# Two expert stages: tiles of 256 rows replaced by tiles of two 128-row chunks and nine tiles of one chunk, in which the rows stand and the weights move

**Profile.** How to read it: one execution, slowest core, us unless ns; L and a number is a source line. 1 busy time by engine, 2 the same in 40 slices (tenths; PEclk the granted TensorE clock), 3 DMA queues, 4 the chain that set the end, 5 groups by cost and what they waited for, 6 DMA issues and landing times. The chain is left out here.

```text
span 4231.9 us, 68425 instructions
## 1 busy us (share of the span) xinstructions
PE 3955.9 (93%) x23968; PEld 3188.2 (75%) x23968; DVE 2976.0 (70%) x4618; ACT 1906.8 (45%) x2757; POOL 1008.1 (24%) x1011
## 2 busy tenths in 40 slices
PE   7899999998699999999977999859999999999998
PEld 4565566564499999999964555558999999999998
DVE  4566676666576776776636888567777777777775
ACT  2555565555344444444414544414444444444443
POOL 2212122211010110110014665312232222222221
PEclk9999999999899999999988999969999999999999
DMA  4000000101266666666641221126666666666664
GB/s 154 25 30 30 17 25 30 32 21 55 95 214 208 204 211 202 210 203 208 208 132 41 85 90 50 50 81 205 209 210 210 210 210 209 209 210 209 209 209 121
DMA packets 379654, 586.51 MB, mean 139 GB/s; under 512 B 26383, under 2 KB 188239, under 8 KB 379279
## 3 DMA queue, kind: packets, MB, share of 16 engines
q1 hardware_dynamic: 343071, 507.00, 36.4%
q0 software_dynamic: 26208, 61.68, 5.9%
q10 hardware_dynamic: 10248, 16.16, 1.1%
HBM read 521.98 MB, written 62.79 MB: 138 GB/s over the span
## 5 line engine op out<-in xcount | busy, mean ns | idle before, releaser
L1288 PE MATMUL bank<-e_xh,e_WH 128*128 128x256 f32 x2496 | 710.1, 284 | 10.8 <-issue 4.2
L1288 PE MATMUL bank<-e_xh,e_WL 128*128 128x256 f32 x2496 | 709.5, 284 | 0.0
L1288 PE MATMUL bank<-e_xl,e_WH 128*128 128x256 f32 x2496 | 709.4, 284 | 0.0
L1150 DVE TENSOR_TENSOR e_WL<-e_raw,e_WH 128x2048 fp32r<-128x2048 f32 x234 | 535.8, 2290 | 217.9 <-ACT e_WH L1144 216.7
L1144 ACT ACTIVATE e_WH<-e_raw 128x2048 fp32r<-128x2048 f32 x234 | 447.0, 1910 | 391.7 <-PE bank L1304 291.9
L1304 PE MATMUL bank<-e_WH,e_hh 128*128 128x512 f32 x1360 | 538.3, 396 | 0.0
L1304 PE MATMUL bank<-e_WL,e_hh 128*128 128x512 f32 x1360 | 534.7, 393 | 0.0
L1304 PE MATMUL bank<-e_WH,e_hl 128*128 128x512 f32 x1360 | 534.2, 393 | 0.0
L1288 PEld LDWEIGHTS bank<-e_xh,e_WH 128*128 128x128 f32 x2496 | 478.1, 192 | 13.7 <-issue 9.2
L1288 PEld LDWEIGHTS bank<-e_xl,e_WH 128*128 128x128 f32 x2496 | 478.1, 192 | 1.5
L1288 PEld LDWEIGHTS bank<-e_xh,e_WL 128*128 128x128 f32 x2496 | 478.0, 192 | 0.0
(11 more groups left out here) (269 smaller groups left out, 8369.1 us busy)
## 6 DMA issues: line engine op xcount, KB each, us to landing
f_raw<-in_w SPq DMA_DIRECT2D x184, 1024.0 KB, 5.3
e_raw<-in_w SPq DMA_DIRECT2D x312, 512.0 KB
e_raw<-in_w SPq DMA_DIRECT2D x78, 1024.0 KB
y<-f_R ACTq DMA_DIRECT2D x23, 512.0 KB, 3.0
f_X<-in_x SPq DMA_DIRECT2D x32, 256.0 KB, 2.6
f_R<-in_x SPq DMA_DIRECT2D x32, 256.0 KB, 3.9
x<-f_R SPq DMA_DIRECT2D x32, 256.0 KB, 2.0
a_X<-x SPq DMA_DIRECT2D x32, 256.0 KB, 3.7
```

The lines of the kernel that those rows point to most:

```text
L1150: dve.tensor_tensor(self.WL(p), self.raw[p % 2], self.WH(p).bitcast(F32), ALU.subtract).then_inc(self.w_ready.sem, 1)
L1288: mm = nc.tensor.matmul(up[n % RING][:, q * ROWS:q * ROWS + ROWS], w, xx[:, c, :], start=(c == 0 and i == 0), stop=(c == DC - 1 and i == 2))
```

**Starting point.**

- time, median of 3 runs: 4244.25 us (4237.25 to 4247.35)
- profiled execution: 4233.8 us, span 4231.9 us, granted clock 0.97
- PE busy: 3955.9 us (93%)
- DVE busy: 2976.0 us (70%)
- ACT busy: 1906.8 us (45%)
- stage 0, 1040 to 2120 us: PE, DVE, DMA: 1038.60 us, 732.30 us, 0.58 (194 GB/s)
- stage 1, 2780 to 4232 us: PE, DVE, DMA: 1407.15 us, 1123.04 us, 0.65 (197 GB/s)

**Reference program.**

```python
# layer 0: experts over the first 1024 x 2 tokens
order = jnp.argsort(flat_idx)                 # 4096 assignments, sorted by expert
xs = xf[order // top_k]
h = gelu(ragged_dot(xs, w1, tokens_per_expert))      # 512 -> 2048
ys = ragged_dot(h, w2, tokens_per_expert)            # 2048 -> 512
out = zeros.at[tok].add(ys * flat_w[order][:, None])
...
# layer 1: experts over all 4096 tokens, chosen by a softmax gate
top_scores, sel = top_k(softmax(x @ gate_w.T), 2)    # 8192 assignments
h = silu(ragged_dot(x_sorted, w1, counts)) * ragged_dot(x_sorted, w3, counts)   # 512 -> 1024
y = ragged_dot(h, w2, counts)                        # 1024 -> 512
out = zeros.at[tok_sorted].add(y * scores_sorted[:, None])
```

**Change tried.** The assignments of an expert are padded to chunks of 128 rows: 39 chunks in stage 0 and 71 in stage 1. Two chunks make a pair; nine tiles of each stage hold one chunk. In stage 0 nine groups of one pair and one single come first, then six pairs; in stage 1 nine groups of three pairs and one single, then four pairs. The slot arithmetic on VectorE grows accordingly (`chunk_slots`). In a single the rows stand in the up projection and 512 (stage 0) or 2 x 256 (stage 1) weight columns move; its hidden rows are turned on TensorE, then split. The last two weight pieces of the tile behind a single are split in that tile itself.

```diff
-NT0 = 2 * TOK0 // ROWS + E - 1
-NT1 = 2 * NTOK // ROWS + E - 1
+GROUPS = 9
+CH0, NP0 = 2 * TOK0 // P + E - 1, 1
+CH1, NP1 = 2 * NTOK // P + E - 1, 3
+KP0, KP1 = (CH0 - GROUPS) // 2, (CH1 - GROUPS) // 2
+NT0, NT1 = KP0 + GROUPS, KP1 + GROUPS
...
+def chunk_slots(dve, then, r, hot, pre, tot, na, np_, kp):
...
+    then(dve.tensor_scalar(r.ch_i, r.inc[:, :, na - 1], float(P - 1), None, ALU.add))
+    then(dve.tensor_scalar(r.ch_i, r.ch_i, P.bit_length() - 1, None, ALU.logical_shift_right))
+    then(dve.tensor_scalar(r.odd_i, r.ch_i, 1, None, ALU.bitwise_and))
...
+class Tile:
+    def __init__(self, j, pairs, singles, chunk, one, behind_one=False, first=False):
...
+        self.m, self.by = (1, 2) if one else (2, 1)
+LATE_PIECES = 2
...
+    def tiles(self, eng, body):
+        n = self.np + 1
+        for i in range(n):
+            body(self.tile(0, i), self.tile(0, i + 1))
+        with eng.Fori(1, GROUPS) as g:
+            for i in range(n):
+                body(self.tile(g, i), self.tile(g, i + 1))
...
+    def pieces(self, t, nxt, late):
+        at = {n: [] for n in range(self.SLOTS + 1)}
+        slots = self.UP if t.one else self.SLOTS
+        n = 0
+        for p in range(self.PIECES - late, self.PIECES):
+            at[n].append((t, p))
+            n += 1
+        if nxt is not None:
+            for p in range(self.PIECES - (LATE_PIECES if t.one else 0)):
+                n = max(n, p + 1 if t.one else 2 * p + 1)
+                at[n if p < self.UP and n < slots else self.SLOTS].append((nxt, p))
+                n += 1
+        return at
...
+                def up_one(t, pc):
+                    pe.wait_ge(w_ready.sem, w_ready.have(t.j, pc))
+                    groups, w_ = (2, ROWS) if gated else (1, 4 * P)
+                    for g in range(groups):
+                        for c in range(DC):
+                            high, low = (cols(w, pc)[:, g, c, :] for w in (x.WH, x.WL))
+                            for i, (xx, w) in enumerate(((x.xh, high), (x.xh, low), (x.xl, high))):
+                                mm = nc.tensor.matmul(one_up(pc)[:, g * w_:g * w_ + w_], xx[:, c, 0:P], w,
+                                                      start=(c == 0 and i == 0), stop=(c == DC - 1 and i == 2))
+                    mm.then_inc(up_done.sem, 2)
+                def turn_one(t, pc):
...
+                    for q in range(PER):
+                        mm = nc.tensor.transpose(one_turned(pc)[:, q * P:q * P + P], hf[:, pc % 2, q * P:q * P + P], k.ident[:, :])
+                    mm.then_inc(h_turned.sem, 1)
+                def body(t, nxt):
+                    pe.wait_ge(xT_ready.sem, xT_ready.have(t.j, MT - 1))
+                    if t.one:
+                        up_one(t, 0)
+                        for pc in range(1, UP):
+                            up_one(t, pc)
+                            turn_one(t, pc - 1)
+                        x.turn(pe, nxt, trb)
+                        turn_one(t, UP - 1)
+                    else:
+                        up_two(t)
+                        if nxt is not None:
+                            x.turn(pe, nxt, trb)
...
-                            for m in range(MT):
+                            for m in range(t.m):
```

More of the change, by code:

```diff
@@ L111, with ends @@
 SPLIT_AT = {8: 0, 10: 1, 13: 2}
+def chunk_slots(dve, then, r, hot, pre, tot, na, np_, kp):
+    wide = lambda v: v.unsqueeze(2).to_broadcast([P, E, na])
+    one = r.one
+    then(dve.tensor_copy(r.tot, tot))
+    for e in range(E):
+        then(dve.tensor_tensor_scan(r.inc[:, e, :], one[:, 0:na], r.tot[:, e, :], 0.0, ALU.mult, ALU.add))
+    then(dve.tensor_scalar(r.ch_i, r.inc[:, :, na - 1], float(P - 1), None, ALU.add))
+    then(dve.tensor_scalar(r.ch_i, r.ch_i, P.bit_length() - 1, None, ALU.logical_shift_right))
+    then(dve.tensor_scalar(r.odd_i, r.ch_i, 1, None, ALU.bitwise_and))
+    then(dve.tensor_scalar(r.ch_i, r.ch_i, 1, None, ALU.logical_shift_right))
+    then(dve.tensor_copy(r.odd, r.odd_i))
+    then(dve.tensor_copy(r.pairs, r.ch_i))
+    then(dve.tensor_tensor_scan(r.pinc, one[:, 0:E], r.pairs, 0.0, ALU.mult, ALU.add))
+    then(dve.tensor_tensor_scan(r.oinc, one[:, 0:E], r.odd, 0.0, ALU.mult, ALU.add))
+    then(dve.tensor_tensor(r.base, r.pinc, r.pairs, ALU.subtract))
+    then(dve.tensor_scalar(r.base, r.base, float(ROWS), None, ALU.mult))
+    then(dve.tensor_scalar(r.end, r.pinc, float(ROWS), None, ALU.mult))
+    then(dve.tensor_tensor(r.away, r.oinc, r.odd, ALU.subtract))
+    then(dve.tensor_scalar(r.away, r.away, float(P), float(ALONE), ALU.mult, ALU.add))
+    then(dve.tensor_tensor(r.away, r.away, r.end, ALU.subtract))
+    then(dve.tensor_tensor(r.off, r.inc, r.tot, ALU.subtract))
+    then(dve.tensor_tensor(r.off, r.off, pre, ALU.add))
+    then(dve.tensor_tensor(r.off, r.off, wide(r.base), ALU.add))
+    then(dve.tensor_tensor(r.tot, r.off, wide(r.end), ALU.is_ge))
+    then(dve.tensor_tensor(r.tot, r.tot, wide(r.away), ALU.mult))
+    then(dve.tensor_tensor(r.off, r.off, r.tot, ALU.add))
+    then(dve.tensor_tensor(r.off, r.off, hot, ALU.mult))
+    then(dve.tensor_reduce(r.u, r.off.rearrange("p e a -> p a e"), AX.X, ALU.add))
+    then(dve.tensor_copy(r.v_i, r.u))
+    then(dve.tensor_scalar(r.w_i, r.v_i, P - 1, None, ALU.bitwise_and))
+    then(dve.tensor_scalar(r.v_i, r.v_i, P.bit_length() - 1, None, ALU.logical_shift_right))
+    then(dve.tensor_copy(r.row, r.w_i))
+    then(dve.tensor_copy(r.u, r.v_i))
+    alone, size, all_odd = float(ALONE // P), 2 * np_ + 1, r.oinc[:, E - 1:E]
+    then(dve.tensor_scalar(r.s, r.u, alone, None, ALU.is_ge))
+    then(dve.tensor_scalar(r.past, r.u, 2.0 * kp, None, ALU.is_ge))
+    then(dve.tensor_scalar(r.c0, all_odd, -1.0, 2.0 * kp - alone, ALU.mult, ALU.add))
+    then(dve.tensor_scalar(r.c1, all_odd, float(size), 2.0 * np_ - 2.0 * kp * size, ALU.mult, ALU.add))
+    then(dve.tensor_scalar(r.s, r.s, r.c0, None, ALU.mult))
+    then(dve.tensor_tensor(r.s, r.s, r.u, ALU.add))
+    then(dve.tensor_scalar(r.s, r.s, float(size), None, ALU.mult))
+    then(dve.tensor_tensor(r.s, r.s, r.c1.to_broadcast([P, na]), ALU.add))
+    then(dve.tensor_scalar(r.v_i, r.u, {1: 128.0, 3: 43.0}[np_], None, ALU.mult))
+    then(dve.tensor_scalar(r.v_i, r.v_i, 8, None, ALU.logical_shift_right))
+    then(dve.tensor_copy(r.g, r.v_i))
+    then(dve.tensor_scalar(r.g, r.g, float(GROUPS), None, ALU.min))
+    then(dve.tensor_tensor(r.u, r.u, r.g, ALU.add))
+    then(dve.tensor_tensor(r.s, r.s, r.u, ALU.subtract))
+    then(dve.tensor_tensor(r.s, r.s, r.past, ALU.mult))
+    then(dve.tensor_tensor(r.chunk, r.u, r.s, ALU.add))
+    def ends(to, n, at, inc):
+        grid = r.grid[:, :, 0:n]
+        then(dve.tensor_tensor(grid, at.unsqueeze(1).to_broadcast([P, E, n]), inc.unsqueeze(2).to_broadcast([P, E, n]), ALU.is_ge))
+        then(dve.tensor_reduce(to, grid.rearrange("p e n -> p n e"), AX.X, ALU.add))
+    ends(r.te2, kp, r.iota[:, 0:kp], r.pinc)
+    ends(r.te1, GROUPS, r.iota[:, 0:GROUPS], r.oinc)
+    then(dve.tensor_scalar(r.c0, all_odd, -1.0, 16.0, ALU.mult, ALU.add))
+    then(dve.tensor_tensor(r.kk_i, r.iota[:, 0:GROUPS], r.c0.to_broadcast([P, GROUPS]), ALU.add))
+    then(dve.tensor_scalar(r.kk_i, r.kk_i, 1, None, ALU.logical_shift_right))
+    then(dve.tensor_copy(r.kk, r.kk_i))
+    then(dve.tensor_scalar(r.kk, r.kk, kp - 8.0, None, ALU.add))
+    ends(r.te1b, GROUPS, r.kk, r.pinc)
+    then(dve.tensor_tensor(r.te1b, r.te1b, r.te1, ALU.subtract))
+    then(dve.tensor_tensor(r.kk, r.iota[:, 0:GROUPS], all_odd.to_broadcast([P, GROUPS]), ALU.is_ge))
+    then(dve.tensor_tensor(r.te1b, r.te1b, r.kk, ALU.mult))
+    then(dve.tensor_tensor(r.te1, r.te1, r.te1b, ALU.add))
+    groups = r.te[:, 0:GROUPS * (np_ + 1)].rearrange("p (g n) -> p g n", n=np_ + 1)
+    then(dve.tensor_copy(groups[:, :, 0:np_], r.te2[:, 0:GROUPS * np_].rearrange("p (g n) -> p g n", n=np_)))
+    then(dve.tensor_copy(groups[:, :, np_], r.te1))
+    then(dve.tensor_copy(r.te[:, GROUPS * (np_ + 1):], r.te2[:, GROUPS * np_:]))
+    then(dve.tensor_scalar(r.te, r.te, float(E - 1), None, ALU.min))
@@ new lines, in slot_tiles @@
+def slot_tiles(r, f, i, na, kp, nt):
+    r.tot, r.inc, r.off = f("tot", E, na), f("inc", E, na), f("off", E, na)
+    r.grid = r.off if na >= kp else None
+    r.ch_i, r.odd_i, r.v_i, r.w_i, r.kk_i = i("ch_i", E), i("odd_i", E), i("v_i", na), i("w_i", na), i("kk_i", GROUPS)
+    r.odd, r.pairs, r.pinc, r.oinc, r.base, r.end, r.away = (f(n, E) for n in ("odd", "pairs", "pinc", "oinc", "base", "end", "away"))
+    r.u, r.row, r.s, r.past, r.g, r.chunk = (f(n, na) for n in ("u", "row", "s", "past", "g", "chunk"))
+    r.c0, r.c1, r.te2, r.te1, r.te1b, r.kk = f("c0", 1), f("c1", 1), f("te2", kp), f("te1", GROUPS), f("te1b", GROUPS), f("kk", GROUPS)
+    r.te, r.one = f("te", nt), f("one", na)
@@ L285, in _ @@
                         e = x0.expert_of(sp, 0)
-                        for p in range(AHEAD):
+                        for p in range(AHEAD + 2):
```

(208 more changed lines are left out.)

287 lines of the change are left out of this document (134 added, 153 removed).

**Effect.** Faster: a run takes 1.2% less time than it did.

The changed kernel took 4192.56 us (median of 4 runs, 4189.32 to 4200.65), the kernel before 4245.07 us (4 runs); the ratio is 0.9882, 95% interval 0.9863 to 0.9902. It is 52 us faster, where 130 us were forecast, and lies inside the range named. The profiled execution of the changed kernel is the slowest of its four (4200.65 us, span 4198.9 us), so the two traces differ by 33 us only, and stages are compared by their own durations. An evacuation is ScalarE's copy of a tile's finished rows out of TensorE's banks; turning is TensorE's transposing of rows.

The account below looks back on a forecast made before the run. Prediction: TensorE bounds both expert stages before the change, weight supply stage 0's new groups. 4244 - 92 (stage 1) - 54 (stage 0) + 15 (slot arithmetic) = 4113 us; predicted 4115 us, range 4045 to 4200.

Parts of the forecast that it names:

- before the change both stages were bound by TensorE, and a single costs it some half a pair: Both expert stages: TensorE paces tiles, 45.5 us each in stage 0, 35.1 us in stage 1; singles take 24.6 and 18.9 us.
- in stage 0 the weight path, not TensorE, sets the pace: Stage 0, pair plus single: 16 weight pieces at 4.75 us at best, 76 us, taken as 80 us; stage 54 us less.
- the longer slot arithmetic is serial: Before stage 1, the longer slot arithmetic stands as a serial chain on VectorE, adding an estimated 15 us.
- I put 21 us with hand-over gaps: Stage 1: a single takes 18.9 us of TensorE's matmuls and turning, put at 21 us with hand-over gaps.
- no loss in the pair behind: Stage 1: all 31 pairs counted at the old 35.1 us each, including those following a single.
- The term of 92 us: Stage 1: 31 pairs at 35.1 us and 9 singles at 21 us, 1277 us for 1369 us, 92 us less.
- the supply was judged by its mean: Stage 1: a group of three pairs and one single needs 24 weight pieces in 126 us, 5.3 us each.

**Why the prediction was right in direction and wrong in size.**

**The main cause.** The change gave 52 us of the 130 us forecast because in stage 1 the nine single tiles gave almost all of their gain back to three delays around each of them: weights that arrive late through two raw buffers, a turning (transposing) of the next tile's rows that waits for GpSimd's root of their variance and VectorE's scaling, and a loop body so long that TensorE's instructions are fetched anew in each round. A group of three pairs and a single lost 11.9 us beyond its 124.2 us of matmuls. With a third raw buffer, the root and the scaling moved ahead, and groups of two pairs, that loss was 2.9 us and the kernel took 4103.8 us, 89 us less than the changed kernel and 11 us from the 4115 us forecast.

**Step that held: before the change both stages were bound by TensorE, and a single costs it some half a pair.** In stage 1, with all three delays taken away, a group of two pairs and a single took 92.0 us; less two pairs of 35.1 us, a single costs 21.8 us. The forecast had 21 us.

**Step that held in its number: in stage 0 the weight path, not TensorE, sets the pace.** Forecast 80 us for a pair and a single, measured 81.5 us; the stage fell by 44.8 us for 54 us forecast. ScalarE's waits moved from TensorE's releases to the landing of weights, 239.6 us for 120 of its 192 pieces. But TensorE itself stood 81.7 us there for the next tile's scaled rows, which stand behind weight splits in VectorE's queue, and only 1.8 us for anything else. No run changed stage 0, so whether the buffers or that order cause its loss is not shown, and the 80 us may be right by luck.

**Step that held: the longer slot arithmetic is serial.** 10.4 us more in the routing before stage 1, for 15 us estimated.

**Step that failed: "I put 21 us with hand-over gaps" for stage 1's singles, and no loss in the pair behind.** The single took 26.8 us and the pair behind it 39.2 us instead of 35.1 us. The term of 92 us measured 15.9 us in the traces. Of the single's 7.9 us beyond 18.9 us of matmuls and turnings, 4.9 us are stands of TensorE for scaled and gated rows, and 2.7 us are turnings and down matmuls that went at 1.2 GHz behind these stands; the forecast had 2.1 us for both. Two more things went wrong in it.

First, the supply was judged by its mean: 24 pieces in 126 us are 5.3 us each, more than the 4.75 us that a piece needs at best, so I saw no limit. But a single uses up six pieces in some 20 us and the buffers are only two. A raw buffer comes free when VectorE reaches that piece's split in its fixed order, behind ScalarE's, and the splits of the two late pieces of the pair behind stand between its own first slots (the steps in which its hidden rows are gated). ScalarE, which before the change had waited 0.2 us in 600 us for landing weights, waited 176.1 us, with a third buffer 14.7 us. That buffer alone brought 34 us.

Second, the loop body was not looked at. Before, the loop over tiles repeated 248 matmuls (each with a weight load), and 1 instruction block was fetched in 600 us; the group of three pairs and a single repeats 876, and 38 blocks were fetched in 600 us. Where the loop goes round, TensorE stood 2.0 us in the changed kernel, and 4.8 to 5.0 us as soon as the other delays no longer covered it, with nothing in the trace to wait for and an instruction block arriving in the stand; the clock then fell and some 2 us more went in the next up matmuls (25.2 us for 23.0). Groups of two pairs (628 matmuls a round), with the other two delays away, fetched 5 blocks in 600 us and had no such stand, and the kernel fell from 4155.7 to 4103.8 us. The shorter groups alone brought 27 us.

The Trainium skill, "Runtime: NRT & Kernel Launch", section "Instruction fetch mechanics", says that instructions come in 16 KiB blocks of 256 instructions, that prefetch is purely sequential, and that a taken branch whose target lies outside the current window of two pages must wait until the target's page is fetched. The traces agree on the blocks and on the wait: 0.62 MB in 38 packets is 16 KB each, and the stand is only there where the body is refetched. They do not agree on a window of two pages: 628 matmuls and as many loads are 1256 instructions, by the page's figure an estimate of five blocks, and were not refetched. The page also gives TensorE room for 2048 instructions; the 876 matmuls and their loads make 1752 before waits and register instructions are counted, so these runs bound the limit only between 628 and 876 matmuls a round.

**A theory of mine that fell.** The chain of waits of the changed kernel showed the most visible stand in the single: 4.0 us until the next tile's rows were scaled, then half clock. Taking it away (the root ahead of the scatter's landing, the statistics and the scaling earlier in VectorE's queue) cut that wait from 24.0 us to 4.0 us in 600 us and left the kernel at 4195.9 us, no faster than the changed kernel's 4192.6 us. The two other delays ran at the same time and came to the front: the stand where the loop goes round grew from 2.0 to 4.9 us, and in one group the single became 3.4 us shorter and the pair behind it 3.4 us longer. So the delays hide each other. The root alone brought nothing either (4190.3 us). The third buffer with the earlier turning brought 37 us, and 89 us with the shorter loop body added.

What stays open: how the 89 us divide, and what the late turning costs by itself. The third buffer and the shorter body alone bring 34 and 27 us, 61 us in sum. The third buffer and the earlier turning bring 37 us with the long body and 61 us with the short one (4103.8 for 4165.2 us). Whether the earlier turning is needed for the rest was not tried (no run had the third buffer and the shorter body without it).

**What to carry to other kernels.**

Where a short stage is put between long ones, ask not only for the mean rate of its supply but for the burst: how many buffers stand ready when it begins, and who must reach which place in its queue before one comes free. Count the instructions of an unrolled loop round, and look at the instruction queue's packets in the loop: if they grow with every round, the back edge costs a stand that the profile calls "issue". A wait at the end of a chain is worth only what the next delay behind it leaves over, so take several away together before the first is acquitted or convicted.

**What the runs showed of the hardware that was not expected.**

A round of 628 matmuls with their weight loads stayed with TensorE, a round of 876 was fetched again each time, some nine blocks of 16 KB, and cost 4.8 to 5.0 us at the back edge when nothing else covered it.

The longest stands cost twice: over 6 us with 0.85 us of matmuls the granted clock was 0.73 (1.2 GHz for part of them), and the next 192 matmuls of the up projection took 25.2 us instead of 23.0 us.

On GpSimd a 128x2 addition took 1.7 to 2.4 us in 15 of the 25 times that it waited for the scatter's landing (2900 to 4000 us of the changed kernel), and 0.22 us in the eight that it waited for VectorE's statistics. With the root ahead of the landing the same instruction took 0.23 us (median of 32, at most 0.23). Why was not tried.
